# Order of tile 0, of the table functions and of the late chains in an audio tower kernel

### Which function is being tuned?

```python
# x (64,125,256) -> 64 sequences of 8 blocks of 16 frames (padded) = 512 tokens of width 256
conv_out = einsum('bnkd,odk->bno', blocks, conv_w) + conv_b
std_pool = sqrt(((blocks - blocks.mean(2, keepdims=True)) ** 2).sum(2) / 15)
max_pool = blocks.max(2)
h = LN(concat([conv_out, std_pool, max_pool]) @ proj_w.T + proj_b) * g + b + pos[:8]
h = h + attn(LN(h))        # linear attention of 16 heads, LN, @ Wo.T + bo
h = h + ffn(LN(h))         # 6 best of 8 tokens: gelu(x @ w_block), the others keep x
h = h + layer(LN(h))       # h1 = LN(x); complex decay filter over the 8 tokens (|phazor|, exp(-|phazor|));
                           # x1 = filter + x; silu(LN(x1) @ w1 + b1) @ w2 + b2 + x1
out = h + (LN(h) @ CB.T) * (SCB / 127) + bias
```

### What was edited?

In tile 0 all eight quads are transposed with only two convolution quads between them, and the maxima of tile 0 are taken before VectorE waits for the last weight transpose. The square root and the exponential of the filter move from tile 1 to tile 2 of ScalarE's program, and the reciprocal between them moves behind the maxima of tile 2. Two matrices (`wblk`, `cbT`) are centred once along their input dimension, so that the feed-forward and codebook products take unnormalised `h` and are scaled by the reciprocal deviation afterwards. The double normalisation before the filter takes one square root of `(1+eps)*var + eps^2` from the same statistics. On TensorE and ScalarE the feed-forward of pair 1 and its gelu come before silu of pair 0, the filter of pair 1 is laid between the products with `w2`, and some warm-up transposes go. GpSimd's `expand_plain` uses `tensor_scalar` instead of `tensor_tensor`.

```diff
@@ SyncE @@
-            for i in range(1, TILES - 1):
-                load_next_x(i)
-            sp.dma_start(proj_raw[:, :, :], a['L0_tok_proj_w'].rearrange("(o p) i -> p o i", p=P)).then_inc(raw_in, 16)
-            sp.dma_start(wblk[:, :, :], a['L0_ffn_w_block'].rearrange("(c p) e -> p c e", p=P)).then_inc(raw_in, 16)
+            load_next_x(1)
             sp.wait_ge(w_T, 16)
             for j, name in enumerate(SMALL):
                 sp.dma_start(small_raw[:, j, :, :], a[name].rearrange("(o p) i -> p o i", p=P)).then_inc(raw_in, 16)
+            load_next_x(2)
...
@@ GpSimd @@
             for dh in range(DH):
                 diagonals(dh)
+            nc.gpsimd.memset(average[:, :], 1.0 / D).then_inc(average_made, 1)
             pool.wait_ge(max_done, TILES)
...
-                    last = nc.gpsimd.tensor_tensor(out=vxp[t % 2][:, :, j, :], in0=vv, in1=mask_seq[:, j:j + 1].unsqueeze(2).to_broadcast([P, 2, D]),
-                                                   op=ALU.mult)
+                    last = nc.gpsimd.tensor_scalar(vxp[t % 2][:, :, j, :], vv, mask_seq[:, j:j + 1], None, ALU.mult)
@@ ScalarE @@
-            tile_a(1, ((0, magnitude), (2, decay), (3, lambda: square(0, 0)), (4, lambda: square(0, 1))))
-            for i in range(2, TILES):
-                tile_a(i, ((1, lambda: conv_out(i - 2)), (3, lambda: square(i - 1, 0)), (5, lambda: square(i - 1, 1))))
+            tile_a(1, ((3, lambda: square(0, 0)), (5, lambda: square(0, 1))))
+            tile_a(2, ((0, magnitude), (1, lambda: conv_out(0)), (3, lambda: square(1, 0)), (5, lambda: square(1, 1)), (6, decay)))
+            tile_a(3, ((1, lambda: conv_out(1)), (3, lambda: square(2, 0)), (5, lambda: square(2, 1))))
...
             square(TILES - 1, 1)
+            conv_out(TILES - 1)
+            conv_comb_out(1)
             std(1)
...
-                act.wait_ge(uvar_step, 2 * pr + 2)
-                nc.scalar.activation(usd[:, 2 * pr:2 * pr + 2], uvar[:, 2 * pr:2 * pr + 2], ACT.Sqrt, bias=eps[:, 0:1]).then_inc(usd_made, 1)
+                act.wait_ge(ln_mv[pr], 2 * LN_L1 + 2)
+                nc.scalar.activation(usd[:, 2 * pr:2 * pr + 2], mv[:, 2 * pr:2 * pr + 2, 1], ACT.Sqrt,
+                                     scale=1.0 + EPS, bias=eps_sq[:, 0:1]).then_inc(usd_made, 1)
...
+            evac_T(T_FFN, 1)
             ln_sqrt(LN_FFN, 1)
+            preload(ACT.Gelu_apprx_tanh)
+            gelu(1)
             preload(ACT.Silu)
-            silu(0, 0)
-            evac_T(T_FFN, 1)
-            for c in range(1, FC):
+            for c in range(FC):
                 silu(0, c)
-            gelu(1)
             preload(ACT.Sqrt)
@@ VectorE @@
                 if i == 0:
+                    maxima(0)
                     dve.wait_ge(w_T, 16)
                 centre(i, summed)
-                maxima(i)
-                if i == 0:
+                if i > 0:
+                    maxima(i)
+                if i == 2:
                     inverse_magnitude()
...
-                dve.wait_ge(ln_out[pr], LN_L1)
                 for t in (2 * pr, 2 * pr + 1):
-                    last = V.tensor_scalar(y[:, t, :], u[:, t, :], urs[:, t:t + 1], None, ALU.mult)
+                    last = V.tensor_scalar(y[:, t, :], h[:, t, :], mv[:, t, 0:1], urs[:, t:t + 1], ALU.subtract, ALU.mult)
...
             ffn_residual(1)
+            u_norm(1)
             l1_norm(1)
-            u_norm(1)
-            mlp_residual(0)
-            normalise(LN_CB, 0, h, u)
             spiral_residual(1)
             normalise(LN_MLP, 1, y, u)
+            mlp_residual(0)
             cb_residual(0)
@@ TensorE @@
-            transpose_quad(0)
-            transpose_quad(1)
-            for q in range(QUADS):
+            for q in range(QUADS // 2):
+                transpose_quad(q)
+            conv_quad(0, (0,))
+            conv_quad(1, (0,))
+            for q in range(QUADS // 2, QUADS):
+                transpose_quad(q)
+            for q in range(2, QUADS):
                 conv_quad(q, (0,))
-                if q + 2 < QUADS:
-                    transpose_quad(q + 2)
-                elif q + 2 == QUADS:
-                    conv_weights_T(QUADS)
-                    conv_weights_T(QUADS + 1)
-            for n in range(QUADS + 2, 2 * QUADS):
+            for n in range(QUADS, 2 * QUADS):
                 conv_weights_T(n)
...
             after_T(T_MLP, 0)
-
             for c in range(FC):
-                if c == 2:
-                    after_ln_T(T_FFN, 1, u, ln_out[1], LN_FFN)
-                if c == 3:
+                if c == 1:
                     ffn_linear(1)
+                if c == 4:
+                    score_linear(1)
                 w1_chunk(0, c)
...
-            linear_tile(1, gT, w2, range(0, FC - 3), FC)
+            linear_tile(1, gT, w2, range(0, 2), FC)
             after_ln_T(T_SPIRAL, 1, y, un_made, 2)
-            linear_tile(1, gT, w2, range(FC - 3, FC), FC).then_inc(w2_done, 1)
+            linear_tile(1, gT, w2, range(2, 4), FC)
             spiral_filter(1)
+            linear_tile(1, gT, w2, range(4, 6), FC)
+            spiral_back(1)
+            linear_tile(1, gT, w2, range(6, FC), FC).then_inc(w2_done, 1)
             stay_warm(psA[:, 0, :], 6)
-            spiral_back(1)
-            after_ln_T(T_CB, 0, u, ln_out[0], LN_CB)
-            stay_warm(psA[:, 0, :], 6)
-            cb_linear(0)
-            stay_warm(psA[:, 0, :], 5)
             after_ln_T(T_MLP, 1, u, ln_out[1], LN_MLP)
-            stay_warm(psA[:, 0, :], 10)
+            after_ln_T(T_CB, 0, h, h3_made, 1)
             after_T(T_MLP, 1)
             for c in range(FC):
+                if c == 3:
+                    cb_linear(0)
                 w1_chunk(1, c)
...
-                pe.wait_ge(ln_out[1], LN_CB + n)
+                pe.wait_ge(h3_made, t)
```

More of the change, by code:

```diff
@@ L148, in build_tower @@
         eps = sb("eps", [P, 1])
+        eps_sq = sb("eps_sq", [P, 1])
+        average = sb("average", [P, P])
         scratch = sb("scratch", [P, 10])
@@ L158, in build_tower @@
         rs = sb("rs", [P, TILES])
-        uvar, usd, urs = sb("uvar", [P, TILES]), sb("usd", [P, TILES]), sb("urs", [P, TILES])
+        usd, urs = sb("usd", [P, TILES]), sb("urs", [P, TILES])
         score = sb("score", [P, TILES])
@@ L215, in build_tower @@
         kx_made, qx_zero, qx_made = sem("kx_made"), sem("qx_zero"), sem("qx_made")
-        uvar_step, usd_made, urs_made, un_made = sem("uvar_step"), sem("usd_made"), sem("urs_made"), sem("un_made")
+        usd_made, urs_made, un_made = sem("usd_made"), sem("urs_made"), sem("un_made")
+        w_mean, w_centred, average_made = sem("w_mean"), sem("w_centred"), sem("average_made")
         vsum_done, vscaled, vmixed = sem("vsum_done"), sem("vscaled"), sem("vmixed")
@@ L318, in _ @@
                 sp.dma_start(small_raw[:, j, :, :], a[name].rearrange("(o p) i -> p o i", p=P)).then_inc(raw_in, 16)
+            load_next_x(2)
+            sp.dma_start(proj_raw[:, :, :], a['L0_tok_proj_w'].rearrange("(o p) i -> p o i", p=P)).then_inc(raw_in, 16)
+            sp.dma_start(wblk[:, :, :], a['L0_ffn_w_block'].rearrange("(c p) e -> p c e", p=P)).then_inc(raw_in, 16)
             load_next_x(TILES - 1)
@@ L351, in _ @@
             nc.gpsimd.memset(eps[:, :], EPS)
+            nc.gpsimd.memset(eps_sq[:, :], EPS * EPS)
             step(nc.gpsimd.memset(ident2[:, :], 0.0))
@@ L656, in gelu @@
             def gelu(pr):
-                preload(ACT.Gelu_apprx_tanh)
                 act.wait_ge(blk_done, pr + 1)
-                nc.scalar.activation(g_act[:, 2 * pr:2 * pr + 2, :], psA[:, 2 + pr, :].rearrange("p (t f) -> p t f", t=2),
-                                     ACT.Gelu_apprx_tanh).then_inc(gelu_done, 1)
+                act.wait_ge(ln_rs[pr], LN_FFN + 1)
+                for t in (2 * pr, 2 * pr + 1):
+                    last = nc.scalar.activation(g_act[:, t, :], psA[:, 2 + pr, (t % 2) * D:(t % 2 + 1) * D],
+                                                ACT.Gelu_apprx_tanh, scale=rs[:, t:t + 1])
+                last.then_inc(gelu_done, 1)
             def u_sqrt(pr):
-                act.wait_ge(uvar_step, 2 * pr + 2)
-                nc.scalar.activation(usd[:, 2 * pr:2 * pr + 2], uvar[:, 2 * pr:2 * pr + 2], ACT.Sqrt, bias=eps[:, 0:1]).then_inc(usd_made, 1)
+                act.wait_ge(ln_mv[pr], 2 * LN_L1 + 2)
+                nc.scalar.activation(usd[:, 2 * pr:2 * pr + 2], mv[:, 2 * pr:2 * pr + 2, 1], ACT.Sqrt,
+                                     scale=1.0 + EPS, bias=eps_sq[:, 0:1]).then_inc(usd_made, 1)
             def filtered(pr):
@@ L680, in _ @@
             ln_sqrt(LN_TOK, 0)
-            conv_out(TILES - 1)
-            conv_comb_out(1)
             ln_sqrt(LN_ATTN, 0)
@@ L712, in _ @@
                     evac_T(T_FFN, 0)
+            u_sqrt(0)
             ln_sqrt(LN_L1, 0)
-            u_sqrt(0)
             evac_T(T_SPIRAL, 0, 'L1_attn_ln_gamma', 'L1_attn_ln_beta')
@@ L720, in _ @@
```

(75 more changed lines are left out.)

### Where does the old version spend its time?

One profiled execution on the slowest core, in us unless ns is written; L12 is line 12 of the kernel. 1 busy time (PEld: TensorE's weight loads), 2 busy tenths in 40 slices (PEclk: granted clock), 3 DMA queues, 4 the chain that ended last, 5 costly groups with the idle time before them and its releaser, 6 DMA issues.

```text
span 264.0 us, 3691 instructions
## 1 busy us (share of the span) xinstructions
PE 232.8 (88%) x1393; PEld 201.1 (76%) x1393; DVE 182.0 (69%) x371; ACT 118.4 (45%) x214; POOL 90.6 (34%) x113
## 2 busy tenths in 40 slices
PE   7679996997999998499898899997969899599994
PEld 7568985885888887385557799986959788397872
DVE  1402894999999999949767678798986643546033
ACT  1324769354364560310853487722622458215521
POOL 5000158999993006002893447000030100303010
PEclk9979999999999999689999999999999999999999
DMA  7999729998868000000000000000000000001001
GB/s 261 265 275 307 169 65 206 294 309 199 171 120 295 25 0 0 0 2 0 0 0 0 2 0 4 0 0 2 1 0 4 0 0 2 0 0 40 2 0 40
DMA packets 8694, 20.20 MB, mean 77 GB/s; under 512 B 1238, under 2 KB 6629, under 8 KB 7142
## 3 DMA queue, kind: packets, MB, share of 16 engines
q1 hardware_dynamic: 8647, 19.96, 28.4%
q10 hardware_dynamic: 30, 0.02, 0.0%
HBM read 19.44 MB, written 0.52 MB: 76 GB/s over the span
## 4 chain that ended last, share of the span: by engine, by line
PE 39%; DVE 38%; ACT 9%; issue 6%; DMA 5%; POOL 2%; SPq 0%; ACTq 0%; DVEq 0%
DVE region_raw L786 7%; DVE kx L800 5%; DMA region_x<-in_x 5%; DVE kx L786 4%; PE psA L1459 4%; DVE comb L950 4%; PE psA L1389 3%; PE psA L1224 3%; PE psA L1476 3%; PE psB L1428 3%; PE psB L1389 3%; PE psB L1476 3%; DVE region_raw L834 3%; PE psA L1273 3%; PE psA L1551 3%
## 5 line engine op out<-in xcount | busy, mean ns | idle before, releaser
L1224 PE MATMUL psA<-region_wT,region_xT 128*128 128x256 f32 x256 | 63.1, 385 | 0.2 <-ACT region_xT L524 0.2
L1224 PEld LDWEIGHTS psA<-region_wT,region_xT 128*128 128x128 f32 x256 | 46.3, 193 | 5.3 <-ACT region_xT L524 0.6
L385 POOL TENSOR_SCALAR diagF<-ident,filt 128x128 f32<-128x128 f32 x16 | 29.0, 1829 | 0.1
L800 DVE TENSOR_TENSOR kx<-region_xT 128x1024 f32<-128x1024 f32 x16 | 19.1, 1230 | 12.8 <-ACT region_xT L524 12.8
L524 ACT ACTIVATE region_xT<-psB 128x512 f32<-128x512 f32 (+3 forms) x36 | 18.0, 542 | 21.0 <-PE psB L1212 21.0
L1212 PE MATMUL psB<-ident,region_x 128*128 128x128 f32 x128 | 19.8, 280 | 7.3 <-DMA region_x<-in_x 7.3
L1212 PEld LDWEIGHTS psB<-ident,region_x 128*128 128x128 f32 x128 | 16.1, 143 | 11.1 <-DMA region_x<-in_x 8.1
L786 DVE TENSOR_TENSOR region_raw<-region_raw 128x2048 f32<-128x2048 f32 (+2 forms) x12 | 17.4, 1447 | 4.0 <-ACT region_raw L537 3.7
L537 ACT ACTIVATE region_raw<-region_raw 128x2048 f32<-128x2048 f32 x8 | 15.3, 1910 | 10.6 <-DVE region_raw L834 10.6
L950 DVE STREAM_TRANSPOSE comb<-region_wT 32x128 f32<-32x128 f32 x64 | 19.3, 302 | 0.8
L834 DVE SCALAR_TENSOR_TENSOR region_raw<-blocksum,region_xT 128x2048 f32<-128x2048 f32 x8 | 18.2, 2319 | 1.2 <-PE psB L1194 1.1
(11 more groups left out here) (188 smaller groups left out, 469.4 us busy)
## 6 DMA issues: line engine op xcount, KB each, us to landing
region_x<-in_x SPq DMA_DIRECT2D x7, 1024.0 KB, 10.0
region_raw<-in_L_tok_conv_w SPq DMA_DIRECT2D x4, 1024.0 KB, 13.1
region_x<-in_L_attn_w SPq DMA_DIRECT2D x2, 1024.0 KB, 6.2
region_x<-in_x SPq DMA_DIRECT2D x1, 960.0 KB
proj_space<-in_L_tok_proj_w SPq DMA_DIRECT2D x1, 768.0 KB, 9.2
region_raw<-in_L_attn_Wk SPq DMA_DIRECT2D x2, 256.0 KB, 9.5
region_raw<-in_L_attn_Wv SPq DMA_DIRECT2D x2, 256.0 KB, 9.3
wblk<-in_L_ffn_w_block SPq DMA_DIRECT2D x1, 256.0 KB, 9.3
```

What stands on the lines that cost most here:

```text
L385: last = nc.gpsimd.tensor_scalar(diagF[:, dh, t, :], ident[:, :], filt[:, t, dh:dh + 1], None, ALU.mult)
L800: made = tree(V.tensor_tensor(out=buf[:, 4 * half:4 * half + 4, :], in0=xT[:, i % 2, k:k + 4, :], in1=xT[:, i % 2, k + 4:k + 8, :], op=op))
L1224: last = M(psA[:, i % 2, 0:D], xT[:, i % 2, 2 * q + k, dh * P:(dh + 1) * P], wT[:, 2 * q + k, dh, :], start=(q == 0 and k == 0 and dh == 0 ...
```

### How long did it take before?

| what | value |
|---|---|
| median of 3 runs | 265.67 us |
| the profiled execution's own time | 265.74 us |
| its span in the trace | 264.0 us |
| busy PE / PE weight loads / DVE / ACT / POOL | 232.8 / 201.1 / 182.0 / 118.4 / 90.6 us |
| chain of waits, share of the span | PE 39%, DVE 38%, ACT 9%, issue 6%, DMA 5%, POOL 2% |
| granted TensorE clock, mean | 0.981 |
| DVE busy from 52.5 to 81.5 us / from 81.5 to 99 us | 28.52 of 29.0 us / 17.19 of 17.5 us |
| PE busy and granted clock from 107 to 119 us | 9.57 of 12.0 us, 0.72 |

### Did it help?

Slower: a run takes 0.6% more time than it did.

The changed kernel takes 267.4 us (median of 20 runs, 266.01 to 269.7), the kernel before 266.48 us (20 runs, 264.09 to 268.71). The ratio is 1.006, with a 95% interval of 1.0036 to 1.0084: slower by about 0.6%, or 1.6 us. The profiled execution of the changed kernel has a span of 266.2 us, against 264.0 us before: this pair lies 2.2 us apart, somewhat more than the times of all runs do.

What follows compares the result with a forecast made beforehand. It took VectorE's program, busy nearly throughout from 44 to 107 us, to bound the first stage. Sum: 265.7 + 6.5 - 8.5 - 1.6 + 1.9 is 264, set to 262.5 us as GpSimd may be faster; range 255 to 270.

Steps and rivals of the forecast that it cites:

- The position row, which VectorE waits for, would be ready near 116.5 us: First stage, GpSimd: after the reciprocal at about 77.5 us, powers 26 us, diagonals 8, clearing and position row 5.
- The rival: First stage, GpSimd: diagonals keep 1.8 us each beside idle VectorE, position row 20 us later still, time about 280 us.
- VectorE would be 4.7 us ahead after tile 0: First stage: the first sum of squares starts near 39 us instead of 43.90, VectorE's stage about 4.7 us earlier.
- The start of the kernel, up to the second pair's projection bias, would lose 6.5 us: Head of the kernel: loses 6.5 us instead of winning 4.7, through the wait for GpSimd and TensorE's low clock.
- The delay of the first pair: Head of the kernel: first pair's normalisation some 7 us late, its transposes some 5 us late.
- the low clock: Head of the kernel: TensorE, idle meanwhile, resumes at a low clock, about 1.5 us more.
- The centring of the weights would hide under the attention: Attention: the centring of weights hides there, with no term in the sum.
- GpSimd's masks hide there: Attention: GpSimd's masks hide under it, with no term in the sum.
- The second pair's filter transposes would come 8.5 us earlier, the loss in the first stage left aside: Before the second pair's filter: transposes near 220.6 us instead of 229.10, 8.5 us earlier with pair 0's share included.
- The way from the first pair's residual to its filter: Before the filter: one normalisation, the step at 226.18 us and a round trip go, 2.9 us for each pair.
- The codebook product on the path would cost 1.9 us: Late part: a codebook product moves onto the path, adding 1.9 us.
- The last normalisation goes, 1.6 us: End of the kernel: the last normalisation goes, winning 1.6 us.

### Why was the prediction wrong?

The time ended slower by 0.6% (267.4 us), and 262.5 us had been forecast, as faster. The main cause of the measured outcome was named in advance: the reciprocal that GpSimd's chain needs was put behind the maxima of tile 2, GpSimd idled until 79.2 us and then worked off powers, sixteen diagonals, clears and the position row in a row, and VectorE stood still for 10.90 us, from 105 to 116 us. That this is the cause was shown: with the position row, the clears and the last tokens' factors put ahead of the diagonals and nothing else changed, the kernel took 257.63 us, 0.9708 of the kernel before. With the first stage put back and only the late chains changed it took 258.91 us, 0.976. So the change contains a gain of 2.4% and a loss of 3.0%. What failed were terms of the sum, one that was put at nothing and three that were mis-sized, and the choice of a time below the sum.

Step by step:

- *The position row, which VectorE waits for, would be ready near 116.5 us.* It was ready at 116.2, partly by luck. The estimate let the powers begin at 77.5 us and gave them 26 us beside a busy VectorE, the diagonals 8 us beside an idle one, and the clears and the row 5; measured were 79.2 us, 22.9, 9.7 and 4.5, and the errors cancelled. The rival, diagonals of 1.8 us each even beside an idle VectorE, fell: with VectorE idle each took 0.6 us, where their mean had been 1.83. The Trainium skill, on the page "SBUF — State Buffer", section "Who interferes with whom", says that a VectorE instruction with two SBUF inputs contends with a GpSimd instruction that reads SBUF, and that this contention is an exclusive lock. By that the same sixteen should be slow beside VectorE's two-input instructions and fast in its pause; this case's traces agree: 28.98 us before, 21.89 us with the reciprocal behind the maxima of tile 1, 9.72 us in the changed kernel, most of it in VectorE's pause.
- *VectorE would be 4.7 us ahead after tile 0.* In the changed kernel it was 3.3 us ahead at the end of the stage. ScalarE's two table functions were out of the way, but TensorE waited 3.79 us for x tile 2, which is now loaded behind seven small weights, and VectorE 0.63 us in turn, as ScalarE squares tile 1 only behind quads of tile 2. In the two executions where VectorE did not wait there, the lead was 4.8 us; in one where it waited 3.30 us, it was 1.5. This order of loads was part of the change, and the prediction gave it no term. The lead did not reach the end, as the wait for GpSimd swallowed it, but GpSimd starts behind the same VectorE program, so what the load takes from VectorE makes the position row late.
- *The start of the kernel, up to the second pair's projection bias, would lose 6.5 us.* Too small: 8.0 in the profiled execution, 5.4 to 8.6 in the four that have this first stage, and about 7.5 by the times of all runs (1.6 us lost in all, 5.9 won behind this point). The delay of the first pair was forecast well, 7 us for 7.2 and 5 for 4.9. The rest was the low clock, for which 1.5 us had been put down: after its gap TensorE ran at 0.53 of the full clock between 121 and 127 us, and the twelve projections took 5.26 instead of 2.76 us (3.98 to 4.22 in the other three).
- *The centring of the weights would hide under the attention.* This is the step that failed outright. The stretch from the second pair's projection bias to the first pair's residual grew from 60.64 to 62.08 us; with the centring left out it was 60.65. TensorE's eight more products took 1.7 us where it had waited 1.18 us for VectorE before, and VectorE's two subtractions, 1.3 us, then held TensorE for 0.68 us in a step in which it had not waited. That GpSimd's masks hide there was right, although they got slower (6.18 instead of 4.03 us a tile): with them put back the stretch was 62.07.
- *The second pair's filter transposes would come 8.5 us earlier, the loss in the first stage left aside.* Slightly too large: 7.7 us. The way from the first pair's residual to its filter got 3.0 us shorter, where 2.9 had been put down. Another 0.8 us, which nobody had forecast, was won between these transposes and the second pair's layer, so that 8.5 us came together there. *The codebook product on the path would cost 1.9 us:* right, 1.7.
- *The last normalisation goes, 1.6 us.* Mis-sized, 0.5. The operations were counted, not the wait that they ended: in the kernel before TensorE waited for the last normalisation for only 0.35 us, because it works through transposes, copy and products of tile 2 before it touches tile 3. With the square root put ahead of the copy the tail, from the last products with `w2` to the last addition, was 11.11 us, as in the changed kernel (11.62 in the kernel before).

The sum of the prediction gave 264 us, 1.7 us under the kernel before. (It also spoke of about 9 us gained late in the kernel; its own terms give 8.2.) In the profiled pair, 2.1 us apart, the misses are 1.5 in the head, 1.4 in the attention and 1.1 at the end, and 0.2 won back at the codebook product: 3.8 us, the distance from -1.7 to 2.1. By the times of all runs (1.6 us slower) the distance is 3.3 us, as the head then counts 1.0 us for 1.5. On top of that the time was set 1.5 us below its own sum, on the ground that GpSimd might be faster than estimated; no row spoke for it. The range reached to 270 us and held the time, but the chance put on faster, 0.62, was too high for a sum that stood 0.6% under the kernel before with a loss of 6.5 against a gain of 8.

### What carries over to other kernels?

When an early input of a slow engine's program is moved later, follow that program to its last instruction and ask which of its results the busy engines need first; here the row that VectorE needed stood last, behind sixteen diagonals that nobody needed for another 90 us, and reordering was worth 3.5%. A duration read beside a busy partner engine is not the duration in its pause, so a chain can neither be costed by the mean of its rows nor be rescued in proportion by starting it earlier: started 14.9 us earlier, it ended 3.9 us earlier. What removing an operation wins is the wait that it ended, read at the engine that waited, and not its length. And two executions of the same first stage can lie 3 us apart, so the share of one stage is read from more than one profile before a term of 1 or 2 us is judged.

### What did the runs show of the hardware?

- On GpSimd a `tensor_scalar` with a column of scalars was slower than the `tensor_tensor` with a broadcast operand that it replaced: 1562 ns against 1040 ns (medians) for 128x512 in f32.
- GpSimd's operations on two to sixteen columns took 0.2 us beside an idle VectorE, and up to 2.35 us beside a busy one.
- The other way round, a VectorE `tensor_tensor` on two columns took 1.25 us beside a GpSimd `tensor_tensor` of 128x512 (both times in the kernel before), where VectorE's reciprocal of the same width took 0.17 us. It was part of the step that the change took out ahead of the filter.
- Between four executions of the same first stage TensorE's wait for one x tile ranged from 2.69 to 5.62 us.
- In the profiles of two variants (the centring left out; the last square root ahead of the copy) the first pair's filter, 32 products that took 4.8 us in the changed kernel, took 7.63 and 6.43 us, at a granted clock of 0.62 from 202 to 210 us and 0.79 from 206 to 214 us. Ten warm-up transposes had stood just ahead of these products in the kernel before. Whether they would prevent this was not tried.
- With the position row ahead of the diagonals TensorE idled for 1.74 us and kept a granted clock of 1.00. In the kernel before it idled for 4.78 us, and the clock was 0.55 from 110 to 115 us; in the changed kernel it idled for 10.84 us, and the clock was 0.53 from 121 to 127 us.
